# A transformer layer on eight cores: input tiles and weight quarters paced differently in the first stage, two later column sums

**Trace summary.** How to read it: one execution, slowest core, us unless ns; L and a number is a source line. 1 busy time by engine, 2 the same in 40 slices (tenths; PEclk the granted TensorE clock), 3 DMA queues, 4 the chain that set the end, 5 groups by cost and what they waited for, 6 DMA issues and landing times.

```text
span 1706.6 us, 27320 instructions; the slowest of 8 cores (1689.4 to 1706.6 us)
## 1 busy us (share of the span) xinstructions
PE 1641.4 (96%) x8507; PEld 823.1 (48%) x8507; DVE 923.3 (54%) x1241; ACT 989.9 (58%) x1245; POOL 158.7 (9%) x255
## 2 busy tenths in 40 slices
PE   3799999999999999998997899999999999999999
PEld 2354444444445445444453455555555555555554
DVE  3842112688888887888668533333443344434442
ACT  4543445788888888787455677777654333333330
POOL 0000000111111111112544000000000000000000
PEclk9999999999999999999999999999999999999999
DMA  8937998644544544548994788888845565566651
GB/s 188 289 104 197 270 289 289 169 132 131 155 137 132 158 133 137 149 137 145 261 321 157 270 304 299 306 290 298 291 169 188 192 219 215 191 218 227 214 188 65
DMA packets 62628, 350.69 MB, mean 205 GB/s; under 512 B 7696, under 2 KB 12432, under 8 KB 27792
## 3 DMA queue, kind: packets, MB, share of 16 engines
q1 hardware_dynamic: 39168, 284.71, 48.3%
q0 software_dynamic: 13376, 45.62, 13.8%
q10 hardware_dynamic: 9936, 18.52, 3.0%
HBM read 368.21 MB, written 14.68 MB: 224 GB/s over the span
## 4 chain that ended last, share of the span: by engine, by line
PE 86%; DMA 6%; DVE 3%; issue 3%; ACT 1%; POOL 0%; SPq 0%; POOLq 0%; DVEq 0%; ACTq 0%
PE ps L1462 23%; PE ps L1452 21%; PE ps L1274 19%; PE ps L1234 11%; PE ps L1296 4%; PE ps L1315 4%; DMA AR<-xg 3%; DMA AR<-w 2%; PE ps L1358 1%; PE ps L1324 1%; DMA AR<-wvr 1%; DVE AR L708 1%; DVE AR L791 1%; DMA x2d<-AR 0%; DMA AR<-xtr 0%
## 5 line engine op out<-in xcount | busy, mean ns | idle before, releaser
L791 DVE SCALAR_TENSOR_TENSOR AR<-AR,small 128x2048 bf16<-128x2048 f32 (+1 forms) x131 | 302.5, 2319 | 311.8 <-ACT AR L1117 311.8
L1117 ACT ACTIVATE AR<-AR,small 128x2048 bf16<-128x2048 f32 (+1 forms) x131 | 256.5, 1960 | 292.7 <-PE ps L1462 238.6
L1452 PE MATMUL ps<-AR 128*128 128x384 bf16 (+1 forms) x2048 | 393.9, 355 | 10.2 <-DVE AR L791 6.0
L1274 PE MATMUL ps<-AR 128*128 128x512 bf16 (+1 forms) x1536 | 393.6, 370 | 0.9 <-DVE AR L648 0.9
L1462 PE MATMUL ps<-AR 128*128 128x512 bf16 (+1 forms) x2048 | 387.6, 352 | 1.1 <-ACT AR L1176 1.1
L997 ACT ACTIVATE AR<-AR 128x2048 f32<-128x2048 f32 x128 | 244.0, 1906 | 133.3 <-DMA AR<-w 120.0
L1452 PEld LDWEIGHTS ps<-AR 128*128 128x128 bf16 x2048 | 201.1, 98 | 202.1 <-issue 19.5
L1462 PEld LDWEIGHTS ps<-AR 128*128 128x128 bf16 x2048 | 200.4, 98 | 188.3 <-issue 1.5
L1049 ACT ACTIVATE AR<-ps,small 128x512 bf16<-128x512 f32 (+2 forms) x416 | 251.0, 632 | 67.0 <-PE ps L1296 26.3
L708 DVE TENSOR_TENSOR AR<-AR 128x512 f32<-128x512 bf16 (+3 forms) x384 | 227.8, 593 | 56.8 <-ACT AR L1049 35.6
L1234 PE MATMUL ps<-AR 128*128 128x512 bf16 x1024 | 227.1, 383 | 5.3 <-DMA AR<-wvr 5.3
(11 more groups left out here) (85 smaller groups left out, 840.0 us busy)
## 6 DMA issues: line engine op xcount, KB each, us to landing
AR<-w SPq DMA_DIRECT2D x256, 1024.0 KB, 6.7
AR<-wkq POOLq DMA_DIRECT2D x32, 512.0 KB, 7.1
AR<-xg SPq DMA_DIRECT2D x15, 1024.0 KB, 19.5
AR<-wvr POOLq DMA_DIRECT2D x16, 512.0 KB, 13.3
AR<-wor POOLq DMA_DIRECT2D x16, 512.0 KB, 16.1
AR<-x2d ACTq DMA_DIRECT2D x16, 448.0 KB, 7.9
AR<-xtr POOLq DMA_DIRECT2D x16, 256.0 KB, 3.0
x2d<-AR POOLq DMA_DIRECT2D x16, 256.0 KB, 7.9
```

The costliest lines, as they stand in the source:

```text
L791: inst = v.scalar_tensor_tensor(out=buf, in0=stg(n)[:, o:o + buf.shape[1]], scalar=TC[1 if k < 64 else 2], in1=buf, op0=ALU.is_ge, op1=ALU ...
L1117: inst = s.activation(out=buf, in_=stg(n)[:, o:o + buf.shape[1]], func=AF.Sign, scale=SGN_S, bias=TB[1 if k < 64 else 2])
L1274: inst = t.matmul(bank(qc % 2)[:, 0:w], wt[:, dc * 128:(dc + 1) * 128], L.xt(dc)[:, c0:c0 + w], start=(dc == 0), stop=(dc == 15))
L1452: inst = t.matmul(bank(fbank(f))[:, 0:w], wcol(fc, dc), L.x2n(dc, p), start=(dc == 0), stop=(dc == 15))
```

**Starting point.**

| | us |
|---|---|
| median of 3 runs | 1736.39 (1704.81 to 1773.10) |
| the profiled execution | 1708.17 |
| its span, slowest core (core 7) | 1706.6 |
| spans of early cores 0 to 3 | 1689.4, 1692.1, 1691.5, 1693.4 |
| spans of late cores 4 to 7 | 1699.2, 1705.8, 1690.6, 1706.6 |
| TensorE busy, core 7 | 1641.4 (96%) |
| VectorE, ScalarE, GpSimd busy | 923.3, 989.9, 158.7 |

**Reference program.**

```python
# x: (4, 2048, 2048) f32; 16 heads of 128; w_qkv (2048, 6144); w1 (8192, 2048); w2 (2048, 8192)
x = x + attn(layernorm(x))       # qkv = ln @ w_qkv + b; causal softmax(q k^T / sqrt(128)) v; @ w_out + b_out
x = x + ffn(layernorm(x))        # gelu(ln @ w1_q^T + b1) @ w2_q^T + b2
# w_q = sign(w) * (|w| >= 0.7 * mean(|w|)), so each of w1, w2 needs its sum of |w| first
```

**Change tried.** GpSimd starts the first weight quarter when tile 0 has landed (before: tile 2), and each further quarter of group 0 only when the one before it has landed. SyncE no longer holds tiles 4 and 5 for quarters 2 and 3. TensorE does the transposes of tile i+1 before the quarters that it may have to wait for. ScalarE's first activation, which comes with a table load, stands inside each branch of the program, behind three DMA issues, and no longer ahead of the branch. The last part's two sums move: the first on early cores from column block 2 to 4, the second from the middle of block 2 to the head of block 3 (late) or 5 (early), and the rstd on ScalarE with them.

```diff
@@ Late / Early
+    F1S = 2        # Late
+    F1S = 4        # Early
@@ sync_program
-                    if n in (4, 5):
-                        q.wait_ge(sem["wv02" if n == 4 else "wv03"], 16)
@@ gpsimd_program, wv_load
                         if g == 0 and p == 0:
-                            gp.wait_ge(*stw(2))
+                            gp.wait_ge(*stw(0))
+                        if g == 0 and p >= 1:
+                            gp.wait_ge(sem[f"wv0{p - 1}"], 16)
                         if g == 1:
                             gp.wait_ge(sem["xn"], 5 + p)
@@ scalar_program (in scalar_start the same two lines go)
                 s.dma_start(out=cn, in_=cons).then_inc(sem["cld"], 16)
+                s.wait_ge(sem["one"], 2)
+                s.activation(out=TWARM, in_=ONEC, func=AF.Ln, bias=EPSC)
@@ scalar_program, FFN columns
-                    if f == 2:
+                    if f == C.F1S + 1:
                         ln2_rstd(NPT - 1)
@@ tensor_program, first stage
                 transposes(2)
-                for n in range(2):
+                v_chain(2, 0, 1)
+                for n in range(3):
                     v_chain(n, 1, 2)
-                v_chain(2, 0, 2)
                 transposes(3)
-                for n in range(3):
+                v_chain(3, 0, 2)
+                for n in range(4):
                     v_chain(n, 2, 3)
-                v_chain(3, 0, 3)
+                transposes(4)
                 for n in range(4):
                     v_chain(n, 3, 4)
-                nv = 4
-                transposes(4)
-                for i in range(5, NK):
+                v_chain(4)
+                transposes(5)
+                nv = 5
+                for i in range(6, NK):
@@ tensor_program, FFN columns
-                    if f == 2:
+                    if f == C.F1S:
                         t.wait_ge(sem["lnv"], 3 * lp)
                         ln2_sum(lp, L.acc1, "a1", 15 * NPT)
...
-                        if f == 2 and dc == 10:
+                        if f == C.F1S + 1 and dc == 0:
                             t.wait_ge(sem["lnv"], 3 * lp + 1)
                             ln2_sum(lp, L.acc2, "a2", 15 * NPT)
```

More of the change, by code:

```diff
@@ L1498, in scalar_start @@
             s.dma_start(out=ident, in_=cbf[:, 0:128]).then_inc(sem["idl"], 16)
-            s.wait_ge(sem["one"], 2)
-            s.activation(out=TWARM, in_=ONEC, func=AF.Ln, bias=EPSC)
         def tensor_start(t):
```

**Forecast.** The prediction took the first stage to be bound by transfers; 2.3 us from it and perhaps 2 us from smoother overlap, off 1708.17, gave about 1704 us, range 1694 to 1735.

**Outcome.** Slower: a run takes 0.92% more time than it did.

The changed kernel took 1721.91 us (median of 4 runs, 1720.59 to 1724.54), the kernel before 1722.26 us with one run more (1704.81 to 1773.10). The medians hide the comparison, since two executions of before (1736.39 and 1773.10 us) are slow ones, of a kind that other kernels here show too, when the cores of a die are granted a lower clock. Without those two the ratio is 1.0092, with an interval of 1.0066 to 1.0119: slower by 0.9%.

A forecast was written before the change was run, and what follows sets the result against it.

The forecast's parts named there:

- within 2%: Whole kernel: the predicted case that the time stays within 2% of the kernel before, chance 0.95.
- 2.3 us: First stage, 10 to 20 us: quarters started at tile 0 fill the DMA room, 10 x (1 - 0.77) = 2.3 us gained.
- smoother overlap: A further term beside the first stage's gain: perhaps 2 us off the whole time.
- strongest way to slower: First stage: last quarter 10 us later than 35.5 us, gapless TensorE some 5 us later, giving 1713 us, still within 2%.
- TensorE's new order: First stage: reordered transposes and partial chains let TensorE work earlier, but no backlog at 86 us is shortened; given nothing.
- The table load: Start of ScalarE: the load hides under the wait for tile 0, which is not what is late; no gain.
- The later second sum: First FFN product: six matmuls, about 1.3 us, fill TensorE's 3.07 us idle; waits for VectorE's weights take it back.
- The early cores: Cores 0 to 3: the sums may give more there, but those cores end 13 us and more before core 7.

**Why the prediction was wrong.**

It said 1704 us, slightly faster than the 1708.17 us of the profiled execution. The range of 1694 to 1735 us and "within 2%" held the measured 1721.91 us and ratio of 1.0092, but the sign was wrong: the change made the kernel 0.9% slower. Below, "late cores" are cores 4 to 7, the slower ones, and times of a stage are means over them.

**The main cause is the chain of single weight transfers.** Each quarter of the V weights is issued only when the one before has landed. Beside the tiles a single quarter took 13.35, 11.72, 11.39 and 12.09 us, so on core 7 the last was there at 62.18 us, against 38.9 us before, when four were queued together. With that wait alone taken out, the tiles still free, the last matmul of the V projection came back from 288.5 to 276.0 us (276.1 before the change), and the ratio fell from 1.0092 to 1.0024.

**The failed step: earlier issue read as a gain of bandwidth.** The prediction counted bytes: the same bytes before the same point, room for 23% in one window of 10 us, so 2.3 us won. It took for granted that a queue with one small transfer in it uses that room. The window's DMA share went only from 0.77 to 0.80 on core 7, and two of the four late cores had no such room: cores 4 and 6 stood at 0.99 there before the change. The first stage lost 12.4 us where 2.3 were to be won. What the count left out is that a chain has a rate of its own, one quarter per 12 us beside the tiles. Without the chain, all four issued at tile 0, each quarter behind the first needed 6 us more, and the last was there at 44.1 us. With tiles 4 and 5 held for the chained quarters as before, a quarter landed in 5 us, but the DMA share on core 4 was 0.71, 0.54 and 0.82 over 30 us of the stage, and the kernel still took 1.0074 of before.

Even the chain apart, the 2.3 us did not come: with four quarters queued from tile 0 the share of that window was 0.85 and the stage ended as before (276.0 against 276.1 us). The other term of the sum, "perhaps 2 us more from smoother overlap", had no number behind it, and no run shows it: with all transfers as before and the rest of the change kept, the stage ended at 275.5 us.

The Trainium skill, in "DMA: Bandwidth & Descriptors", section "Queues, rings and completion order", says that each DMA engine serves the queues that have work in turn, packet by packet. The traces agree in direction: on core 7 a single quarter took 11.4 to 13.4 us beside the tiles' queue, 4.9 and 5.0 us without it.

**The mechanism named for a slower end was right and mis-sized.** As its strongest way to slower, the prediction allowed for a last quarter 10 us late and 5 us of loss. It counted from 35.5 us, which is the landing of the third quarter; the fourth was there at 38.9 us. The last quarter was 23 us late on core 7, and 21 to 27 us on the others, and the stage ended 12.4 us later. Tile 10, from which TensorE has no more gaps, was transposed at 95.36 instead of 84.60 us. What stands behind the wait in program order carries it on: transposes, ScalarE's copy, the next norm, then the release of a tile buffer; the DMA share at 70 to 80 us fell to 0.35.

**TensorE's new order was given nothing.** That is right with transfers as before (the last V matmul at 275.5 against 276.1 us). Under the chain it was worth 4.6 us: with the old order put back that matmul moved from 288.5 to 293.1 us and the ratio to 1.0119.

**The table load gained nothing, as said.** ScalarE's load at the start (2.04 us) was dropped; the one left came at 12.87 us behind three DMA issues, where before a second load had stood at 12.40 us. No run takes this part alone; with it kept and all transfers as before, the first stage ended as before.

**The later second sum: called neutral, and it cost.** The second layernorm's second column sum moved six matmuls later. The prediction had it that the wait behind the sum takes the 1.3 us of gain back. The wait at the sum did shrink, from 3.07 to 1.78 us. But the rstd, ScalarE's reciprocal standard deviation of the second layernorm, moved along with it, behind a gelu and a pass over a weight slab of 1.91 us that waits for a DMA, and was done 10.2 instead of 6.7 us after the sum began. VectorE's products and weight slabs follow it, and TensorE waited 7.97 us. The head of the first FFN product, from its first matmul to its eighth column block, went from 44.9 to 48.7 us. With the rstd put back on late cores, and no chain of quarters, it took 45.3 us, where without that it was 49.5 us. So the head's loss is shown to be the rstd's. Its worth in the whole is less sure: the ratio was 1.0004 with the rstd back and 1.0024 without, but on different chips, each beside its own runs of the kernel before, and the whole product stayed at 414.3 to 417.0 us, against 409.8 to 411.0 before the change. Measured side by side, the late cores' mean span was 1704.6 us before, 1705.5 with the rstd back and no chain, and 1707.4 with the kernel before plus the later sums and rstd alone.

**The early cores (0 to 3) were judged rightly.** The later sums and rstd alone took the mean of their spans from 1690.8 to 1684.5 us, side by side, but they end before the late cores, and that run's ratio was 0.9999 [0.9975, 1.0023].

Open: with the rstd back, the late cores wait 2.7 to 4.2 us for the second weight threshold's sum in the first FFN product, which no late core did in the trace before the change. The kernel before with the later sums and rstd alone, run on the same chip, shows it too, with 1.2 to 2.7 us on three late cores; no run isolates why. That four quarters queued together fare better beside the tiles than four in a chain is measured; why a longer queue gets more of the engines is not.

**What to carry to other kernels.**

Waiting for one transfer before issuing the next makes a rate out of a latency: price the chain as the number of links times the time that one link takes in company (50 us here), and hold it against all of them queued at once (33 us here). When a wait lies on an in-order engine, list what stands behind it; here weights 23 us late also starved the tile loads behind them. Before counting idle room as time to be won, look at every core that can be the slowest: two of four had none. And when an operation is moved to let one engine work on, look at the neighbour that moves along with it on another engine: 1.3 us won at the sum cost 3.8 us behind it.

**What the runs showed of the hardware.**

A gap on TensorE can cost more than its length. The windows of core 7 after, two stretches right behind the wait of 7.97 us at the head of the first FFN product:

```profile
951.00:955.00 4.00, 3.91 (x10) 1.42 (x11) 4.00 (x5) 0.00 (x0) 0.00 (x0) 0.50 0.43 150
955.00:959.00 4.00, 4.00 (x16) 1.59 (x15) 4.00 (x5) 1.87 (x2) 0.00 (x0) 0.78 0.31 115
```

and of core 7 before, behind a gap of 1.63 us:

```profile
937.00:941.00 4.00, 3.61 (x16) 1.49 (x16) 4.00 (x5) 0.00 (x0) 0.00 (x0) 1.00 0.42 129
```

A granted clock of 0.50 is the lower level, 1.2 of 2.4 GHz. The 32 matmuls behind the long gap took 9.87 us, where two groups of 16 take 2 x 3.61 = 7.22: another 2.65 us. The length alone does not decide. In the trace before, a group of 16 such matmuls stands behind a gap of 2.34 us on core 5 and on core 6:

```profile
944.05 3.61 PE L1452 MATMUL ps<-AR 128*128 128x512 bf16 x16 [2.34 <-DVE AR L791]
928.55 5.30 PE L1452 MATMUL ps<-AR 128*128 128x512 bf16 x16 [2.34 <-DVE AR L791]
```

On core 5 the granted clock from 944 to 948 us was 1.00, on core 6 from 928 to 932 us it was 0.60.

A table load of ScalarE took 1.28 us in every place where the traces show one, before the rstd and behind it. The Trainium skill, in "ScalarE: Activation LUTs", section "What ACT_TABLE_LOAD costs", gives about 1283 ns, and the traces agree.
